# Row statistics taken earlier around an eigenvector's sign, and VectorE scaling three groups of rows

### What does this kernel compute?

```python
def _layernorm(x, axis=-1, eps=1e-05):
    m = jnp.mean(x, axis=axis, keepdims=True)
    v = jnp.var(x, axis=axis, keepdims=True)
    return (x - m) / jnp.sqrt(v + eps)

# layer 1: a spectral layer; the eigenvectors U of a 128 x 128 graph Laplacian
_, U = jnp.linalg.eigh(L_norm)
agg = jnp.einsum('mn,bnd->bmd', U.T, features)
h = jax.nn.relu(agg @ W1 + b1)
out = h @ W2 + b2
return jnp.einsum('nm,bmd->bnd', U, out)
...
x = _layernorm(x + _L0_gnn_ref(x, adj, ...))
x = _layernorm(x + _L1_gnn_ref(x, adj, ...))
```

### Which lines change?

The first set of rows shrinks from 48 to 28 (seven groups). Their statistics go into the chained steps from the ninth on, and the seven small operations that turn statistics into mean and variance follow them one by one in later gaps of the same run; only what the gaps do not hold is done after the run. The reciprocal of the root moves ahead of the last steps of the sign. The 36 other rows get their statistics on VectorE in the group pipeline: 8 ahead of the first group and up to 10 in each of the first three group steps, and the statistics of the first three sums are put off by four steps each. VectorE, not ScalarE, scales the products of groups 4, 5 and 6, each with one operation over 512 columns. TensorE does `lin` of groups 4 and 5 between the turn of Z and the products that give U, and the transposed U after the first `hid`. GpSimd's rows are those of groups 6 to 15, and the root of the second set comes two steps later.

```diff
-FIRST, REST = slice(0, B * 3 // 4), slice(B * 3 // 4, B)
+FIRST, REST = slice(0, 28), slice(28, B)
-LEAD = 6
-AHEAD = 8
-HOLD = 12
+LEAD = FIRST.stop // TPG
+BY_ACT = 4
+AHEAD = 6
+HOLD = 8
+POOL_ROWS = 6
...
             pool.wait_ge(f1["ready"], 2)
-            for g in range(G - LEAD):
+            for g in range(POOL_ROWS, G):
+                if g == LEAD:
+                    pool.wait_ge(f1["ready"], 4)
                 b = (g + 1) * TPG - 1
...
+            first_norm = list(range(7))
+            norm_at = {}
+            def norm_step(k):
+                Q = FIRST
+                me, mo, qe, qo = stx[:, Q, 1], stx[:, Q, 4], stx[:, Q, 2], stx[:, Q, 5]
+                if k == 0:
+                    need(n[0])
+                    norm_at[0] = did(v.tensor_tensor(lnt[:, 0, Q], me, mo, ALU.subtract))
...
+                if k == 6:
+                    need(norm_at[4])
+                    axpy(lnt[:, 2, Q], lnt[:, 0, Q], 0.25, lnt[:, 1, Q]).then_inc(s_acta, 1)
...
-                        if chained[0] > HOLD:
-                            row_stats(min(1, FIRST.stop - seen[0]))
+                        if chained[0] > HOLD and seen[0] < FIRST.stop:
+                            row_stats()
+                        elif chained[0] > HOLD and first_norm:
+                            norm_step(first_norm.pop(0))
...
-            row_stats(FIRST.stop - seen[0])
+            row_stats(max(0, FIRST.stop - seen[0]))
+            for k in first_norm:
+                norm_step(k)
...
-            finish_norm(FIRST)
...
             pick = did(v.tensor_tensor(sg[:, 53:54], sg[:, 31:32], top, ALU.subtract))
+            input_root(FIRST)
             from_sqrt()
...
             v.tensor_scalar(Z[:, :], Z[:, :], top, sc(TWOS), ALU.mult, ALU.mult).then_inc(s_ask, 1)
-            input_root(FIRST)
...
+            def scale_group(g):
+                dve.wait_ge(f1["lin"], g + 1)
+                v.tensor_tensor(group(HT, g).rearrange("p (b d) -> p b d", d=D),
+                                bank[lin_bank(g)][:, :].rearrange("p (b d) -> p b d", d=D),
+                                rstd[:, g * TPG:(g + 1) * TPG].unsqueeze(2).to_broadcast([N, TPG, D]),
+                                ALU.mult).then_inc(f1["lin_scaled"], 1)
+            scale_group(BY_ACT)
             from_pe()
             v.tensor_copy(UT[:, :], bank[0][:, N:2 * N]).then_inc(f1["u"], 1)
-            row_stats(B)
+            for g in range(BY_ACT + 1, LEAD):
+                scale_group(g)
+            row_stats(8)
...
-                if t == L1 + 5:
+                if t == L1 + 7:
                     need(n[0])
                     finish_norm(REST)
-                if t == L1 + 6:
-                    input_root(REST)
-                    input_shift(REST, 3)
...
-                    add_and_stats(t - L1 - 4, bank[3][:, :], f1["res"], f1["added"])
+                    add_only(t - L1 - 4, bank[3][:, :], f1["res"], f1["added"])
+                    if t - L1 - 4 < 3:
+                        row_stats(10)
+                    else:
+                        stats_of(t - L1 - 4, f1["added"])
+                    if t - L1 - 4 in (4, 5, 6):
+                        stats_of(t - L1 - 8, f1["added"])
+                    if t == L1 + 7:
+                        input_root(REST)
+                        input_shift(REST, 3)
...
-            for g in range(LEAD):
+            for g in range(BY_ACT):
                 scaled_rows(g)
...
-                    if g + LEAD < G:
-                        act.wait_ge(f1["ready"], 1 if (g + LEAD) * TPG < FIRST.stop else 3)
-                        scaled_rows(g + LEAD)
+                    if LEAD - 1 <= g < G - 1:
+                        act.wait_ge(f1["ready"], 3)
+                        scaled_rows(g + 1)
...
             turn(bank[0][:, 0:N], Z[:, :]).then_inc(s_pe, 1)
+            lin(4)
             ask()
             t.matmul(bank[0][:, 0:N], QT[:, :], ZT[:, :], start=True, stop=True).then_inc(s_pe, 1)
+            lin(5)
             pe.wait_ge(f1["u"], 1)
-            t.matmul(bank[0][:, N:2 * N], ZT[:, :], QT[:, :], start=True, stop=True).then_inc(s_pe, 1)
-            for g in range(4, AHEAD):
-                lin(g)
...
                     ins.then_inc(f1["hid"], 1)
-                    if g + AHEAD < G:
+                    if g == 0:
+                        t.matmul(bank[0][:, N:2 * N], ZT[:, :], QT[:, :], start=True, stop=True).then_inc(s_pe, 1)
+                    if g + AHEAD < LEAD + 4:
                         lin(g + AHEAD)
+                    elif LEAD <= g < G - 4:
+                        lin(g + 4)
```

More of the change, by code:

```diff
@@ L255, in build @@
         d0 = stage_sems("l0d", "affine tr added")
-        f1 = stage_sems("l1", "w_sum w_centred turned turned_copied lin lin_copied ready u normed normed_pool hid hid_relu val val_copied res added")
+        f1 = stage_sems("l1", "w_sum w_centred turned turned_copied lin lin_copied lin_scaled ready u normed normed_pool hid hid_relu val val_copied res added")
         g2 = stage_sems("l2a", "normed tr tr_copied proj q_copied v_copied gath weights node node_copied relu logit")
@@ L652, in _ @@
             seen = [0]
+            first_norm = list(range(7))
[6 more added lines that the diff above has]
+                    norm_at[0] = did(v.tensor_tensor(lnt[:, 0, Q], me, mo, ALU.subtract))
+                if k == 1:
+                    norm_at[1] = did(v.tensor_tensor(lnt[:, 1, Q], qe, qo, ALU.add))
+                if k == 2:
+                    norm_at[2] = did(v.tensor_tensor(mean[:, Q], me, mo, ALU.add))
+                if k == 3:
+                    need(norm_at[0])
+                    norm_at[3] = did(v.tensor_tensor(lnt[:, 0, Q], lnt[:, 0, Q], lnt[:, 0, Q], ALU.mult))
+                if k == 4:
+                    need(norm_at[1])
+                    norm_at[4] = did(v.tensor_scalar(lnt[:, 1, Q], lnt[:, 1, Q], 1.0 / D, EPS, ALU.mult, ALU.add))
+                if k == 5:
+                    need(norm_at[2])
+                    norm_at[5] = did(v.tensor_scalar(mean[:, Q], mean[:, Q], 0.5, None, ALU.mult))
+                if k == 6:
+                    need(norm_at[4])
+                    axpy(lnt[:, 2, Q], lnt[:, 0, Q], 0.25, lnt[:, 1, Q]).then_inc(s_acta, 1)
             def row_stats(k=1):
@@ L1153, in _, with add_only, stats_of @@
             input_shift(FIRST, 1)
+            def scale_group(g):
[5 more added lines that the diff above has]
+            scale_group(BY_ACT)
             from_pe()
             v.tensor_copy(UT[:, :], bank[0][:, N:2 * N]).then_inc(f1["u"], 1)
-            row_stats(B)
-            def add_and_stats(g, src, ready, signal):
+            for g in range(BY_ACT + 1, LEAD):
+                scale_group(g)
+            row_stats(8)
+            def add_only(g, src, ready, signal):
                 dve.wait_ge(ready, g + 1)
                 v.tensor_tensor(group(X, g), src, group(X, g), ALU.add).then_inc(signal, 1)
+            def stats_of(g, signal):
                 dve.wait_ge(signal, g + 1)
@@ L1165, in add_and_stats @@
                     did(v.bn_stats(stx[:, g * TPG + k, :], tile(X, g, k)))
+            def add_and_stats(g, src, ready, signal):
+                add_only(g, src, ready, signal)
+                stats_of(g, signal)
             def with_row(dst, src, row):
@@ L1222, in _ @@
                     dve.wait_ge(f1["normed"], t - L1 - 3)
-                    dve.wait_ge(f1["normed_pool"], min(t - L1 - 3, G - LEAD))
-                    add_and_stats(t - L1 - 4, bank[3][:, :], f1["res"], f1["added"])
+                    if t - L1 - 4 >= POOL_ROWS:
+                        dve.wait_ge(f1["normed_pool"], t - L1 - 3 - POOL_ROWS)
+                    add_only(t - L1 - 4, bank[3][:, :], f1["res"], f1["added"])
[8 more added lines that the diff above has]
+                        input_shift(REST, 3)
                 if t - L2A in range(G):
@@ L1528, in _ @@
                     a.activation(buf[1][g % 2][:, :], bank[1][:, :], ACT.Relu, bias=c("l1b1")).then_inc(f1["hid_relu"], 1)
-                    if g + LEAD < G:
-                        act.wait_ge(f1["ready"], 1 if (g + LEAD) * TPG < FIRST.stop else 3)
-                        scaled_rows(g + LEAD)
+                    if LEAD - 1 <= g < G - 1:
+                        act.wait_ge(f1["ready"], 3)
+                        scaled_rows(g + 1)
                     act.wait_ge(f1["ready"], 2 if g * TPG < FIRST.stop else 4)
-                    for k in range(TPG if g >= G - LEAD else TPG - 1):
+                    for k in range(TPG if g < POOL_ROWS else TPG - 1):
                         b = g * TPG + k
@@ L1833, in _, with scaled @@
             pe.wait_ge(wy["copied"], 2 * LEVELS + 4)
+            def scaled(g):
+                if BY_ACT <= g < LEAD:
+                    pe.wait_ge(f1["lin_scaled"], g - BY_ACT + 1)
+                else:
+                    pe.wait_ge(f1["lin_copied"], g + 1 if g < BY_ACT else g + 1 - (LEAD - BY_ACT))
             def lin(g):
```

(6 more changed lines are left out.)

### Where does the old version spend its time?

How to read it: one execution, slowest core, us unless ns; L and a number is a source line. 1 busy time by engine, 2 the same in 40 slices (tenths; PEclk the granted TensorE clock), 3 DMA queues, 4 the chain that set the end, 5 groups by cost and what they waited for, 6 DMA issues and landing times.

```text
span 1165.2 us, 17681 instructions
## 1 busy us (share of the span) xinstructions
PE 1012.7 (87%) x4508; PEld 745.5 (64%) x4508; DVE 875.6 (75%) x3822; ACT 614.6 (53%) x1939; POOL 254.4 (22%) x808
## 2 busy tenths in 40 slices
PE   4888777777777977787999989989999999999996
PEld 3666666666666543366977767778644446668885
DVE  6999988888888999999586768776454445555776
ACT  2333333333333897966874541126696555556555
POOL 6444444444444101010200000000000000000496
PEclk9999999999999997989999999999999999999998
DMA  5000000000000000001000000000000000000013
GB/s 175 1 1 2 2 1 2 1 1 1 2 1 1 1 1 1 0 2 73 1 2 1 1 1 1 1 1 2 1 1 1 0 1 1 0 1 1 6 50 90
DMA packets 11668, 12.48 MB, mean 11 GB/s; under 512 B 688, under 2 KB 9136, under 8 KB 11312
## 3 DMA queue, kind: packets, MB, share of 16 engines
q1 hardware_dynamic: 11568, 11.37, 3.2%
HBM read 7.17 MB, written 4.19 MB: 10 GB/s over the span
## 4 chain that ended last, share of the span: by engine, by line
PE 51%; DVE 36%; issue 6%; ACT 5%; POOL 1%; DVEq 1%; ACTq 0%; POOLq 0%
PE bank L2065 14%; PE bank L2073 9%; PE bank L1674 6%; DVE RT L582 4%; DVE sm L582 4%; ACT OT L1617 2%; DVE sm L779 2%; PE bank L1975 2%; PE bank L1963 2%; PE bank L1927 2%; DVE scr L577 2%; PE bank L2010 1%; PE bank L1865 1%; PE bank L1999 1%; PE bank L1875 1%
## 5 line engine op out<-in xcount | busy, mean ns | idle before, releaser
L1674 PE MATMUL bank<-RT 128*128 128x128 f32 (+62 forms) x504 | 173.0, 441 | 76.8 <-DVE RT L582 74.1
L1674 PEld LDWEIGHTS bank<-RT 128*128 128x128 f32 x504 | 126.7, 311 | 125.5 <-DVE RT L582 123.3
L2065 PE MATMUL bank<-H,wih_sb 128*128 128x256 f32 (+2 forms) x624 | 203.0, 474 | 2.1 <-ACT OT L1617 2.1
L1617 ACT ACTIVATE OT<-bank,bsum 128x256 f32<-128x256 f32 (+2 forms) x312 | 150.5, 565 | 92.9 <-PE bank L2073 77.6
L2065 PEld LDWEIGHTS bank<-H,wih_sb 128*128 128x128 f32 x624 | 117.4, 190 | 79.1 <-issue 48.9
L1393 ACT ACTIVATE colw<-buf,mt 128x1 f32<-128x1 f32 x126 | 37.2, 295 | 176.8 <-POOL mt L451 176.8
L520 POOL TENSOR_TENSOR lnt<-stx 128x16 f32<-128x16 f32 x3 | 1.0, 334 | 535.8 <-DVE stx L1309 535.8
L2073 PE MATMUL bank<-OT,whh_sb 128*128 128x256 f32 (+2 forms) x384 | 113.8, 439 | 3.7 <-DVE OT L1298 3.7
L2073 PEld LDWEIGHTS bank<-OT,whh_sb 128*128 128x128 f32 x384 | 72.0, 190 | 39.0 <-issue 13.6
L1674 PE MATMUL bank<-RT,buf 128*128 128x127 f32 (+62 forms) x252 | 84.8, 434 | 0.7 <-DVE buf L582 0.6
L1286 DVE TENSOR_TENSOR OT<-OT 128x256 f32<-128x256 f32 (+2 forms) x48 | 23.7, 495 | 73.4 <-ACT OT L1617 73.4
(11 more groups left out here) (523 smaller groups left out, 2419.8 us busy)
## 6 DMA issues: line engine op xcount, KB each, us to landing
out<-X SPq DMA_DIRECT2D x16, 256.0 KB, 2.4
wih_sb<-wih SPq DMA_DIRECT2D x1, 1024.0 KB, 6.2
whh_sb<-whh SPq DMA_DIRECT2D x1, 1024.0 KB, 8.2
mat<-mats SPq DMA_DIRECT2D x1, 704.0 KB, 4.8
adj_sb<-adj SPq DMA_DIRECT2D x1, 64.0 KB, 1.9
adjT_sb<-adj_t SPq DMA_DIRECT2D x1, 64.0 KB, 2.1
X<-x SPq DMA_DIRECT2D x4, 0.5 KB, 10.7
col<-cols SPq DMA_DIRECT2D x1, 23.0 KB, 1.8
```

The costliest lines, as they stand in the source:

```text
L1617: ins = a.activation(cut(to, w), cut(gate_bank(w, h, j), w), GATE_FN[j], bias=bsum[:, 4 * (w - 1) + j:4 * (w - 1) + j + 1])
L1674: return t.matmul(dst, column.to_broadcast([N, N]), sel, start=True, stop=True)
L2065: ins = t.matmul(cut(gate_bank(w, h, j), w), wih_sb[:, w - 1, j * D:(j + 1) * D], x_in, start=(w < SKIPS or i == 0 or j in (0, 2)), stop=( ...
```

### What were the times without the change?

| what | before |
|---|---|
| time, median of 3 runs | 1165.77 us (1165.71 to 1165.8) |
| time of the profiled execution, and its span | 1166.94 us, 1165.2 us |
| busy: TensorE matmuls / VectorE / ScalarE / GpSimd | 1012.7 / 875.6 / 614.6 / 254.4 us |
| mean granted TensorE clock | 0.981 of full speed |
| chain that ended last, by engine | TensorE 51%, VectorE 36%, issue 6%, ScalarE 5% |

### What was expected?

VectorE was taken to bound the kernel around the sign of Z, TensorE from its turn on; gains of 4.3, 1.7 and 1.5 us (about 7.5) less 1.8 and 0.3 give 5.4 us net: 1160.4 us, range 1158.2 to 1163.0.

### Faster or slower?

Run time stayed within half a per cent, down by 0.4%.

| | before | after |
|---|---|---|
| time, median of 7 runs each | 1165.77 us (1165.54 to 1165.9) | 1161.27 us (1160.45 to 1161.56) |
| ratio to before, 95% interval | | 0.996 (0.9949 to 0.9972) |
| profiled execution, its span | 1166.94 us, 1165.2 us | 1160.51 us, 1158.8 us |

The kernel is faster by 4.5 us, about 0.4%. The profiled executions lie 6.4 us apart, more than the medians. Executions of one program differ by about 1 us, and two traces of the kernel before, shown in the last experiment, differ in where TensorE was granted half its clock; what makes up the rest of the difference was not traced.

The account below looks back on a forecast made before the run.

Parts of the forecast that it names:

- Z 4.3 us earlier: Before the sign stage: 3.56 and 1.14 us leave the path, about 0.4 us is lost, Z comes about 4.3 us earlier.
- The clock stays full: TensorE behind Z: idle time nearly vanishes, four groups of products take 3.8 us instead of 5.54, 1.7 us less.
- Filling the waits for copies: TensorE around U: full-clock products for U, and `lin` of groups 4 and 5 during copies of ZT and U, some 1.5 us.
- Given back at the second root, 1.8 us: Group steps: second set's root comes later, ScalarE's scaling of group 7 waits for it, then TensorE for about 1.8 us.
- 6.0 us of moved VectorE work: Group steps: 20 more statistics (4.0 us) and three scalings of about 0.69 us on VectorE, most of it hidden.
- ScalarE's later scalings, 0.3 us: ScalarE's scalings of later groups: a cost of perhaps 0.3 us.
- The prediction's slower case: Group steps: all 6.0 us show beside the 1.8 us wait, clock still falls (1.7 us), about 1167.8 us; chance slower 0.03.

Follow-up runs that it names:

- the last experiment: The kernel before, unchanged, traced a second time; one run, 1166.39 us.

### Why was the prediction right in its direction, and where its terms were off?

**Main cause.** The change makes Z ready 4.6 to 4.8 us earlier, because 18 row statistics (3.56 us) and the seven variance operations (1.14 us) no longer stand between the last twisted run and the scaling of Z: it starts at 545.97 us and not at 550.56 or 550.76 us in two traces of the kernel before. The measured gain is 4.5 us (1165.77 to 1161.27 us). With 23 spare statistics put in that place of the new kernel, so that Z was as late as before, the kernel took 1167.09 us, a ratio of 1.0001 to before: all the rest of the change together gains nothing that can be measured. Behind Z there are gains and losses, and they nearly cancel: from the scaling of Z to the start of the last of the 16 `hid` groups (below: the stretch) it takes 52.23 us after, 53.20 and 52.33 us before.

**Z 4.3 us earlier: right.** It was 4.59 us in the first traces. The gaps of the run took all 28 statistics and six of the seven variance steps; the last one and the reciprocal, now ahead of the end of the sign, cost 3.56 + 1.14 - 4.59 = 0.11 us, where 0.4 us were set down.

**The clock stays full: right in mechanism, and in size for one execution of the kernel before.** Before, TensorE idled 4.36 us until Z and then had a granted clock of 0.50 from 551 to 554 us and 0.68 to 559.2 us, where 1.00 is the upper level, 2.4 GHz, and half of it the lower, 1.2 GHz. After, it has no such pause and 1.00 in all windows from 546 to 570 us. The kernel before with 18 unused matmuls in the pause kept 1.00 too, did the four groups of products in 3.89 us instead of 5.54, its stretch was 50.84 us, and it took 1164.87 us. The fall thus costs 2.36 us in one execution of the kernel before and 1.49 us in another, where TensorE idled 3.23 us and the clock was 0.85 in the first of these windows. The prediction had 1.7 us for the four groups, where 5.54 - 3.89 = 1.65 us were found, and put the faster products for U into its next term; but it took its prices from the first execution alone. The Trainium skill, page "TensorE: Matmul & The Clock Gate", section "Part 1: The HAM clock gate (the 'warmup' mystery)", says that the array runs at one of these two rates and that recent activity decides which; the traces here agree: behind the pauses of TensorE (4.36 and 3.23 us in the two traces of before, 5.18 us with Z made late, 2.57 us when ScalarE scaled all groups) the granted clock fell, to between 0.50 and 0.76 in the lower of the windows 551 to 554 and 554 to 559.2 us, and where the pause was filled it stayed at 1.00.

**Filling the waits for copies: about right.** With TensorE's old order around U in the new kernel, two waits of 0.38 us came back and the stretch was 1.05 us longer, though the time did not rise (1160.78 us, in four runs that spread over 3.6 us). The two products for U took 0.80 and 0.79 us before and 0.49 us each where the clock stayed full, 0.61 us less. The prediction put both at some 1.5 us together; in these traces they come to 1.66 us.

**Given back at the second root, 1.8 us: right in size, in part right in cause.** The step from the seventh to the eighth `hid` takes 4.64 us where a step without `lin` takes 2.64, a loss of 2.00 us. The prediction blamed only the chain through the reciprocal and ScalarE's scaling of group 7. With the reciprocal moved ahead of the addition and statistics the step still took 3.84 us, so that chain explains 0.80 us; the remainder contains a 0.73 us wait of the `val` products for VectorE's addition of the bias row, which comes late because the moved statistics and the 36-row variance stand ahead of it. That most of the 6.0 us of moved VectorE work would hide was right: these 2.00 us are what shows of it.

**ScalarE's later scalings, 0.3 us: the step that failed by size.** ScalarE scales groups 13 to 15 in the last steps, where there is no `lin` left and a step is short. There the last four `hid` stand 2.86, 2.97 and 2.97 us apart, before 2.65, 2.64 and 2.64: a loss of 0.87 us, three times what was set down. In the timeline ScalarE runs relu, four scalings and three normalisations in each of these steps, some 2.97 us without a pause, and `hid` waits for the scalings.

**The sum.** Forecast were 5.4 us net; 4.5 us were measured, because behind Z less was gained over the shorter of the two traced executions of the kernel before (1.49 us for the clock, 1.05 us for the order: 2.54 us, where 3.2 were forecast) and more was given back (2.00 + 0.87 = 2.87 us, where 2.1 were). By these terms the stretch would be 0.33 us longer than before, and in the traces it is 0.10 us shorter. Most of this difference is a loss of the kernel before that the change removed and the prediction did not list: one of its late steps without `lin`, from the `hid` at 592.87 us to that at 595.83 us, takes 2.96 us instead of 2.64, with the variance of a set of 32 rows on VectorE in it. In the kernel after this variance falls into a step with `lin`, which takes the usual 3.54 us. The prediction's slower case is also added up wrongly: with its 0.3 us for ScalarE it comes to 1168.1 us and not to 1167.8.

**What the change could not leave out.** The earlier Z needs VectorE's scaling of three groups, which was not measured by itself: with ScalarE scaling all seven groups ahead of its first relu, the second `hid` waited 2.57 us, the clock fell again, and the kernel took 1165.14 us.

### What carries over to other kernels?

When a serial chain on one engine ends in work that it does not itself need, move that work into the gaps of the chain or behind its end; what is then gained is the earlier end, and the work pushed behind has to be followed to the first engine that waits for it. Where the waiting engine is TensorE, look at its granted clock behind the wait: here the shorter wait also ended a slow start that cost 1.5 to 2.4 us. And when the pacing engine gets faster in one stretch, find the engine that was just keeping up (here ScalarE, which had to hand over three groups) before counting the gain.

### What was not expected of the hardware?

The same program had its half-clock stretches in different places and of different length in two executions: the kernel before was granted 0.50 from 551 to 554 us in one trace, behind a pause of 4.36 us for Z, and 0.85 in another, behind one of 3.23 us, which goes with 0.87 us of difference in the stretch behind. Differences of under 1 us were therefore read from the trace, between two instructions of the changed stage, and not from the times.
